# Weighted values in a fused attention block: full-width matmuls with zeros, or matmuls of 64 feature columns

## The chip, the cores and the metric

The kernel runs on the 8 cores of one Trainium2 chip, each with an eighth of the tokens and no talk between cores. The metric is the device time in microseconds of the slowest core; lower is better.

## What is computed

Input is x of 4 x 8192 tokens with 1024 features. With LN a layer norm without gain and bias, the reference is

```
x = x + LN(attention(LN(x)))
x = x + LN(ffn(LN(x)))
```

The attention runs over the 16 heads of one and the same token, not over tokens: q = x Wq + bq; a latent of 256 features, x Wdown + bdown, gives keys and values by Wup; then

```
att = softmax(einsum('bthd,btgd->bthg', q, k) / 8)     # 16 x 16 per token
out = einsum('bthg,btgd->bthd', att, v)                # 64 features per head
attention = out.reshape(B, T, 1024) @ Wout + bout
```

(apply_rope is written with the token as its position and turns q and k of one token alike, so their products are unchanged; the kernel leaves it out.) The ffn is silu(x Wg) * (x Wu) times Wd with 3072 hidden features and integer weights scaled by 1/127.

## The kernel before

Each core has 4096 tokens in 8 tiles of 512. A first phase does the attention of all tiles and writes x1 to memory; a second phase does the ffn with all its weights in SBUF. The change touches the first phase only.

In a tile the tokens are taken in 64 groups of 8. For a group, the 128 partitions (or columns) of a score matrix stand for 16 heads x 8 tokens: heads of even number and their 8 tokens are the first 64 (r = 0), odd heads the last 64 (r = 1). `scores` (L604) multiplies q and k of a group to a 128 x 128 matrix, with 8 more rows that mask all pairs of different tokens; `exps` on ScalarE takes the exponential, `turn` (L616) transposes it on TensorE, `turned` (L934) copies it to SBUF as PT. `attend(n)` then handles 8 groups: the weighted sum of the values goes to PSUM bank B_O, the row sums, by matmuls with ones (L638, L639), to bank B_Z. `over_z` on ScalarE forms 1 / sum by logarithm and exponential (L799, L801), and `output` on VectorE (L946) multiplies and writes aoT, 8 chunks of 128 features by tokens: partitions 0 to 63 are the features of an even head, 64 to 127 those of an odd one. `wout` (L584, L586) is the output projection; L584 and L567 are bias matmuls on 33 partitions.

The stationary side of the product is vz: for a group j, 128 partitions (key head and token) by 64 value features. In the kernel before, the values of group j stand in columns 64 + 128 j to 128 + 128 j of vz, with 64 columns of zeros before and after. L630 takes the columns [values, zeros], L632 the columns [zeros, values]; the two accumulate into the same 128 partitions of PSUM, so that the products of even heads come out on the lower 64 partitions and those of odd heads on the upper 64. The zeros are written once, at L950.

The values reach vz by memory: `turn_v` in SyncE's program writes 256 tokens to v_d (L281), waits, and reads them back in 16 transfers, one per head (L291), into 8 partitions each. SyncE issues these in one queue with the loads of x (L272, L297) and, at the end, of the weights of the second phase (L326, L332).

The order of work is written out by hand: a tile has 16 slots; in slot s TensorE does the scores of four groups, a piece of the dense work of this and the next tile (`dense`: projections, transposes, output projection), then `turn` in odd and `attend` in even slots, and another dense piece. The other engines run through the same slots. PSUM banks 5 to 7 are a ring for the dense work (RING). In the start-up VectorE does the statistics of the first tile, `ln1` (L860, L861, L864), the two memsets, and then its first copies `xp` (L880), for which TensorE's transposes (L517) wait; the latent matmuls (L529) follow. GpSimd (POOL) finishes the layer norms and issues the casts of the second phase's weights to memory (L417).

Of the kernel before, what the change touches and what calls it, by code (L numbers as in the profile page):

```python
# [27 lines left out]
NG = NT // 8  # L28
# [16 lines left out]
SB1 = {}  # L45
# [20 lines left out]
def build_program():  # L66
# [26 lines left out]
    with ExitStack() as st:  # L93
# [12 lines left out]
        ps = st.enter_context(nc.psum_tensor("ps", [128, 8, 512], F32)).ap()  # L106
        psb = ps.rearrange("p b f -> p (b f)").bitcast(BF16).rearrange("p (b f) -> p b f", b=8)

        def region(table, name, dt=BF16):
            off, n = table[name]  # L110
            a = arena[:, off // 2:(off + n) // 2]
            return a if dt == BF16 else a.bitcast(dt)
# [13 lines left out]
        lat = region(SB1, "lat").rearrange("p (k n) -> p k n", k=2)  # L126
        vtm = region(SB1, "vtm").rearrange("p (s d) -> p s d", s=4)

        vz = region(SB1, "vz")
        P = region(SB1, "P").rearrange("p (q g e) -> p q g e", q=4, g=4)  # L130
        PT = region(SB1, "PT").rearrange("p (o g r e) -> p o g r e", o=2, g=8, r=2)
        rz = region(SB1, "rz", F32).rearrange("p (o n) -> p o n", o=2)
# [39 lines left out]
        v_zero, v_bn, v_bo = sem("v_zero"), sem("v_bn"), sem("v_bo")  # L172
# [16 lines left out]
        B_S, B_T, B_O, B_Z, B_RING = 0, 2, 3, 4, 5  # L189
# [69 lines left out]
        def sp_program(e):  # L259
# [14 lines left out]
            def turn_v(t, half):  # L274

                n = 2 * t + half
                e.wait_ge(v_v, 2 * n + 2)
                e.wait_ge(a_v, 2 * n + 2)
                if n > 0:
                    e.wait_ge(s_vz, 256 * n)  # L280
                e.dma_start(v_d[256 * half:256 * (half + 1), :].rearrange("(s p) d -> p s d", p=128),  # L281
                            vtm[:, 2 * half:2 * half + 2, :]).then_inc(s_vs, 16)
                e.wait_ge(s_vs, 16 * (n + 1))
                if t > 0:
                    e.wait_ge(p_av, 8 * (t - 1) + 4 * half + 4)
                for g in range(H):
                    p0 = (g % 2) * 64 + (g // 2) * 8
                    src = v_d.rearrange("(j t) (g d) -> g t j d", t=8, g=H)[g, :, 32 * half:32 * half + 32, :]
                    dst = vz[p0:p0 + 8, 64 + 4096 * half:64 + 4096 * (half + 1)].rearrange(
                        "p (j e) -> p j e", e=128)[:, :, 0:64]  # L290
                    e.dma_start(dst, src).then_inc(s_vz, 16)  # L291

            def load_xr(t, s):
# [10 lines left out]
                load_xin(0, s)  # L304
            load_xin(1, 0)
            load_xin(1, 1)
            e.wait_ge(v_zero, 1)
            for T in range(-1, TILES):
                if T >= 0:
                    turn_v(T, 1)  # L310
# [160 lines left out]
        def pe_program(e):  # L471
# [147 lines left out]
            def attend(n):  # L619
                if not 0 <= n < NO * TILES:  # L620
                    return
                t, o = divmod(n, NO)
                if o % 4 == 0:
                    e.wait_ge(s_vz, 256 * (2 * t + o // 4 + 1))
                if n >= 1:
                    e.wait_ge(v_o, n)
                e.wait_ge(v_pt, n + 1)
                for g in range(8):
                    j = 8 * o + g
                    e.matmul(ps[:, B_O, g * 64:(g + 1) * 64], vz[:, 64 + 128 * j:192 + 128 * j],  # L630
                             PT[:, n % 2, g, 0, :], start=True, stop=False)
                    mm = e.matmul(ps[:, B_O, g * 64:(g + 1) * 64], vz[:, 128 * j:128 * j + 128],  # L632
                                  PT[:, n % 2, g, 1, :], start=False, stop=True)
                mm.then_inc(p_av, 1)

                if n >= 1:
                    e.wait_ge(a_lnz, n)
                e.matmul(ps[:, B_Z, :], c_ones[:, 64:192], PT[:, n % 2, :, 0, :], start=True, stop=False)  # L638
                e.matmul(ps[:, B_Z, :], c_ones[:, 0:128], PT[:, n % 2, :, 1, :], start=False,  # L639
                         stop=True).then_inc(p_z, 1)  # L640
# [49 lines left out]
            for u in range(TILES):  # L690
                e.wait_ge(v_xp2, 4 * (u + 1))
                for m in range(24):
# [4 lines left out]
                    for k in range(8):  # L697
                        mm = e.matmul(ps[:, m % 2, :], wg[:, k, m * 128:(m + 1) * 128], xT2[:, k, :],  # L698
                                      start=(k == 0), stop=(k == 7))
# [155 lines left out]
        def dve_program(e):  # L855
# [91 lines left out]

            for s in range(SUB):
                ln1(0, s)
            e.memset(vz, 0.0).then_inc(v_zero, 1)  # L950
            e.memset(bo[0:64, :], 0.0).then_inc(v_zero, 1)
            e.wait_ge(s_const, 128)
            e.wait_ge(a_bq, 1)
# [2 lines left out]
            for n in range(-SLOTS, SLOTS * TILES + 5):  # L956
                T, s = divmod(n, SLOTS)
                if T == -1 and s == 2:
                    e.wait_ge(s_bvo, 32)
                    e.wait_ge(v_zero, 2)  # L960
                    e.tensor_copy(bo[0:1, :], rows).then_inc(v_bo, 1)
                    e.wait_ge(v_bo, 1)
                    e.tensor_tensor(bo[32:33, :], rows, bo[0:1, :], ALU.subtract).then_inc(v_bo, 1)
                rowmax(n + 1)
                if s % 2 == 1:
                    output((n - 3) // 2)
                dense(T, s, 0, xp, no_part, keys, queries, values, no_part)
                if s % 2 == 1:
                    turned((n - 1) // 2)
                if s % 4 == 1:  # L970
                    ln1(T + 2, s // 4)
                dense(T, s, 1, xp, no_part, keys, queries, values, no_part)
                if s in (0, 4):
                    projected(T - 1, 2 + s // 4)
                elif s in (8, 12):
                    projected(T, s // 4 - 2)
# [130 lines left out]
```

## Time and profile before

| | |
|---|---|
| time, median of 3 runs | 1706.67 us (1703.85 to 1707.28) |
| profiled execution, its own time | 1709.19 us |
| its span on the slowest core | 1707.6 us (other cores from 1689.4) |
| mean granted clock of TensorE | 0.971 to 0.978 of full speed |
| first phase, to the first ffn matmul | about 689 us |
| second phase | about 1018 us |
| busy in the span: TensorE, VectorE, ScalarE, GpSimd | 1522.8, 696.1, 580.4, 286.5 us |

The profile is of one execution on the slowest core. Times count from its first instruction. PE is TensorE's matmuls and PEld its weight loads, DVE is VectorE, ACT ScalarE, POOL GpSimd, SPq the queue of SyncE; "arena" is the one SBUF tensor in which vz and nearly all else lies, "ps" all of PSUM. A matmul's duration includes its way through the array, so in a stream the distance from start to start tells its cost.

### The profile page before, as it was taken

What the parts mean: (1) busy time and instruction counts of PE and PEld (TensorE: products, weight loads), DVE (VectorE), ACT (ScalarE), POOL (GpSimd) and SP (SyncE); (2) the same over time, 40 slices, a digit from 0 to 9 for tenths busy, and PEclk for the clock granted to TensorE, in tenths of its full rate; (3) what the DMA queues carried; (4) which work ended last, traced back from release to release, by engine and by line L of the source; (5) the groups of instructions that cost most, each with busy time, mean ns of one, the idle gap of its engine ahead of it and who ended that gap; (6) DMA issues with size and microseconds to landing.
All of it is one profiled execution on the core that took longest, in us unless ns stands there. A gap on an engine that the chain in (4) does not pass through costs nothing.

```text
span 1707.6 us, 25917 instructions; the slowest of 8 cores (1689.4 to 1707.6 us)
## 1 busy us (share of the span) xinstructions
PE 1522.8 (89%) x8800; PEld 731.4 (43%) x8800; DVE 696.1 (41%) x1092; ACT 580.4 (34%) x1171; POOL 286.5 (17%) x511
## 2 busy tenths in 40 slices
PE   0487898988989872999999999999999999999997
PEld 0243444444444440444444444444444444444443
DVE  1664777767767641223214224214223223223212
ACT  1264767667676651211112112111111211211111
POOL 1112343343434343001001001001001001001000
PEclk9998999999999996899999999999999999999999
DMA  9464577677774777501201201202102202102101
GB/s 154 101 105 116 151 172 138 181 148 158 189 131 148 154 226 275 197 1 62 87 1 62 87 1 67 83 1 75 74 1 74 75 1 75 74 1 75 50 1 62
DMA packets 114429, 163.53 MB, mean 96 GB/s; under 512 B 71997, under 2 KB 73021, under 8 KB 113598
## 3 DMA queue, kind: packets, MB, share of 16 engines
q1 hardware_dynamic: 105022, 120.45, 22.4%
q0 software_dynamic: 9280, 41.42, 13.9%
q8 instruction: 75, 1.23, 0.3%
q14 instruction: 52, 0.43, 0.1%
HBM read 144.55 MB, written 60.82 MB: 120 GB/s over the span
## 4 chain that ended last, share of the span: by engine, by line
PE 72%; SPq 7%; DMA 6%; DVE 6%; issue 4%; POOL 3%; ACT 1%; DVEq 0%; POOLq 0%; ACTq 0%
PE ps L698 20%; PE ps L709 19%; PE ps L684 19%; SPq L291 4%; DMA arena<-x 4%; PE ps L553 3%; PE ps L586 2%; DMA v_d<-arena 2%; SPq L332 1%; DVE stat L860 1%; DVE stat L861 1%; PE ps L529 1%; PE ps L569 1%; POOL arena L429 1%; PE ps L666 1%
## 5 line engine op out<-in xcount | busy, mean ns | idle before, releaser
L698 PE MATMUL ps<-arena 128*128 128x512 bf16 x1536 | 364.5, 380 | 1.0 <-DVE arena L988 1.0
L709 PE MATMUL ps<-arena 128*128 128x512 bf16 x1536 | 363.3, 379 | 0.0
L684 PE MATMUL ps<-arena 128*128 128x512 bf16 x1536 | 336.3, 379 | 0.0
L1015 DVE SCALAR_TENSOR_TENSOR arena<-ps,arena 128x512 bf16<-128x512 f32 x192 | 132.7, 691 | 498.1 <-PE ps L709 498.1
L843 ACT ACTIVATE arena<-ps 128x512 bf16<-128x512 f32 x192 | 114.4, 596 | 505.8 <-PE ps L698 505.8
L403 POOL TENSOR_SCALAR stat<-stat 128x1 f32<-128x1 f32 x128 | 29.6, 231 | 1307.3 <-DVE stat L864 1305.3
L698 PEld LDWEIGHTS ps<-arena 128*128 128x128 bf16 x1536 | 150.5, 98 | 183.2 <-issue 3.0
L709 PEld LDWEIGHTS ps<-arena 128*128 128x128 bf16 x1536 | 150.4, 98 | 181.9 <-issue 1.1
L684 PEld LDWEIGHTS ps<-arena 128*128 128x128 bf16 x1536 | 149.4, 98 | 176.3
L788 ACT ACTIVATE arena<-ps,ngmax 128x128 bf16<-128x128 f32 x512 | 145.5, 368 | 61.2 <-DVE ngmax L925 61.2
L553 PE MATMUL ps<-arena 128*128 128x512 bf16 x512 | 127.7, 396 | 21.9 <-ACT arena L750 21.2
L586 PE MATMUL ps<-arena 128*128 128x512 bf16 x512 | 128.7, 397 | 0.0
L833 ACT ACTIVATE arena<-arena,stat 128x1024 f32<-128x1024 f32 x32 | 36.7, 1148 | 248.5 <-POOL stat L407 248.5
L860 DVE BATCH_NORM_STATS2 stat<-arena 128x6 f32<-128x512 f32 x96 | 66.4, 691 | 90.6 <-DMA arena<-x 56.4
L925 DVE TENSOR_REDUCE ngmax<-ps 128x4 f32<-128x512 f32 x128 | 88.0, 687 | 35.4 <-PE ps L604 33.0
L553 PEld LDWEIGHTS ps<-arena 128*128 128x128 bf16 x512 | 49.1, 101 | 77.7 <-issue 32.8
L429 POOL TENSOR_TENSOR arena<-arena 128x1024 f32<-128x1024 f32 x32 | 75.2, 2349 | 38.7 <-DMA arena<-x 33.2
L405 POOL TENSOR_TENSOR stat<-stat,mhalf 128x1 f32<-128x1 f32 x128 | 74.1, 579 | 19.6 <-POOL stat L403 0.9
L1002 DVE SCALAR_TENSOR_TENSOR arena<-ps,stat,arena 128x1024 f32<-128x1024 f32 x32 | 41.1, 1284 | 83.9 <-ACT arena L833 83.9
L586 PEld LDWEIGHTS ps<-arena 128*128 128x128 bf16 x512 | 46.3, 101 | 64.9 <-issue 22.7
L825 ACT ACTIVATE arena<-arena,stat 128x1024 bf16<-128x1024 f32 x32 | 39.7, 1241 | 100.3 <-POOL stat L407 71.1
L517 PE MATMUL ps<-c_ident,arena 128*128 128x128 bf16 x256 | 19.7, 230 | 59.2 <-ACT arena L734 30.7
(67 smaller groups left out, 1394.2 us busy)
## 6 DMA issues: line engine op xcount, KB each, us to landing
arena<-x SPq DMA_DIRECT2D x64, 512.0 KB, 5.5
arena<-x_d SPq DMA_DIRECT2D x64, 512.0 KB, 5.0
x_d<-arena POOLq DMA_DIRECT2D x32, 512.0 KB, 4.9
y<-arena SPq DMA_DIRECT2D x32, 512.0 KB, 2.7
v_d<-arena SPq DMA_DIRECT2D x16, 512.0 KB, 7.1
arena<-v_d SPq DMA_DIRECT2D x256, 32.0 KB
arena<-wg_b SPq DMA_DIRECT2D x3, 2048.0 KB, 21.6
arena<-wu_b SPq DMA_DIRECT2D x3, 2048.0 KB, 24.8
```

The lines of the kernel that those rows point to most:

```text
L405: e.tensor_tensor(s4[:, 14:15], s4[:, 13:14], mhalf, ALU.pow).then_inc(g_pow, 1)
L429: e.tensor_tensor(xr[:, n % 3, :], xr[:, n % 3, :], xm[:, n % 2, :], ALU.add).then_inc(g_x1, 1)
L553: mm = e.matmul(ps[:, b, :], wq[:, k, c * 128:(c + 1) * 128], xT[:, k, :], start=(k == 0), stop=(k == 7))
L586: mm = e.matmul(ps[:, b, :], aoT[:, c, s * 128:(s + 1) * 128], wo[:, c, half * 512:(half + 1) * 512], start=False, stop=(c == 7))
L684: mm = e.matmul(ps[:, b, :], hb[:, k, s * 128:(s + 1) * 128], wd[:, k, half * 512:(half + 1) * 512], start=(k == 0), stop=(k == 23))
L698: mm = e.matmul(ps[:, m % 2, :], wg[:, k, m * 128:(m + 1) * 128], xT2[:, k, :], start=(k == 0), stop=(k == 7))
L709: mm = e.matmul(ps[:, 2 + m % 2, :], wu[:, k, m * 128:(m + 1) * 128], xT2[:, k, :], start=(k == 0), stop=(k == 7))
L788: ex = e.activation(P[:, n % 4, g, :], ps[:, B_S + n % 2, g * 128:(g + 1) * 128], AF.Exp, bias=ngmax[:, j:j + 1])
L843: e.activation(hb[:, m, :], ps[:, m % 2, :], AF.Silu, scale=QSCALE).then_inc(a_silu, 1)
L860: e.bn_stats(s4[:, 0:6], first)
L925: e.tensor_reduce(ngmax[:, 4 * i:4 * i + 4], ps[:, B_S + n % 2, :].rearrange("p (g e) -> p g e", g=4), AX.X, ALU.max, negate=True).then_in ...
L1015: e.scalar_tensor_tensor(hb[:, m, :], ps[:, 2 + m % 2, :], QSCALE, hb[:, m, :], ALU.mult, ALU.mult).then_inc(v_h, 1)
```

## The change

vz loses its zeros: the values of group j stand in 64 columns from 64 j, and only 4096 columns of the region are used. Each of the two matmuls of a group loads these 64 columns as its stationary side and writes only 64 partitions of PSUM, the lower ones for even heads (PT[..., 0, :]) and the upper ones for odd heads (PT[..., 1, :]); neither accumulates. The transfers of L291 write contiguous rows. The memset of vz is gone, with SyncE's wait for it; one memset, of the bias rows, remains.

```diff
--- before.py
+++ after.py
@@ -126,7 +126,7 @@
         lat = region(SB1, "lat").rearrange("p (k n) -> p k n", k=2)
         vtm = region(SB1, "vtm").rearrange("p (s d) -> p s d", s=4)
 
-        vz = region(SB1, "vz")
+        vz = region(SB1, "vz")[:, 0:NG * 64]
         P = region(SB1, "P").rearrange("p (q g e) -> p q g e", q=4, g=4)
         PT = region(SB1, "PT").rearrange("p (o g r e) -> p o g r e", o=2, g=8, r=2)
         rz = region(SB1, "rz", F32).rearrange("p (o n) -> p o n", o=2)
@@ -286,8 +286,7 @@
                 for g in range(H):
                     p0 = (g % 2) * 64 + (g // 2) * 8
                     src = v_d.rearrange("(j t) (g d) -> g t j d", t=8, g=H)[g, :, 32 * half:32 * half + 32, :]
-                    dst = vz[p0:p0 + 8, 64 + 4096 * half:64 + 4096 * (half + 1)].rearrange(
-                        "p (j e) -> p j e", e=128)[:, :, 0:64]
+                    dst = vz[p0:p0 + 8, 2048 * half:2048 * (half + 1)].rearrange("p (j e) -> p j e", e=64)
                     e.dma_start(dst, src).then_inc(s_vz, 16)
 
             def load_xr(t, s):
@@ -304,7 +303,6 @@
                 load_xin(0, s)
             load_xin(1, 0)
             load_xin(1, 1)
-            e.wait_ge(v_zero, 1)
             for T in range(-1, TILES):
                 if T >= 0:
                     turn_v(T, 1)
@@ -627,10 +625,10 @@
                 e.wait_ge(v_pt, n + 1)
                 for g in range(8):
                     j = 8 * o + g
-                    e.matmul(ps[:, B_O, g * 64:(g + 1) * 64], vz[:, 64 + 128 * j:192 + 128 * j],
-                             PT[:, n % 2, g, 0, :], start=True, stop=False)
-                    mm = e.matmul(ps[:, B_O, g * 64:(g + 1) * 64], vz[:, 128 * j:128 * j + 128],
-                                  PT[:, n % 2, g, 1, :], start=False, stop=True)
+                    e.matmul(ps[0:64, B_O, g * 64:(g + 1) * 64], vz[:, 64 * j:64 * j + 64],
+                             PT[:, n % 2, g, 0, :], start=True, stop=True)
+                    mm = e.matmul(ps[64:128, B_O, g * 64:(g + 1) * 64], vz[:, 64 * j:64 * j + 64],
+                                  PT[:, n % 2, g, 1, :], start=True, stop=True)
                 mm.then_inc(p_av, 1)
 
                 if n >= 1:
@@ -947,7 +945,6 @@
 
             for s in range(SUB):
                 ln1(0, s)
-            e.memset(vz, 0.0).then_inc(v_zero, 1)
             e.memset(bo[0:64, :], 0.0).then_inc(v_zero, 1)
             e.wait_ge(s_const, 128)
             e.wait_ge(a_bq, 1)
@@ -957,7 +954,7 @@
                 T, s = divmod(n, SLOTS)
                 if T == -1 and s == 2:
                     e.wait_ge(s_bvo, 32)
-                    e.wait_ge(v_zero, 2)
+                    e.wait_ge(v_zero, 1)
                     e.tensor_copy(bo[0:1, :], rows).then_inc(v_bo, 1)
                     e.wait_ge(v_bo, 1)
                     e.tensor_tensor(bo[32:33, :], rows, bo[0:1, :], ALU.subtract).then_inc(v_bo, 1)
```

## Rows read from the trace of the kernel before

**Rows 1.** The page, its first line.

```profile
span 1707.6 us, 25917 instructions; the slowest of 8 cores (1689.4 to 1707.6 us)
```

**Rows 2.** Stages: window, length, busy us (instructions) per engine, clock, DMA share, GB/s.

```profile
390.00:460.00 70.00, 61.58 (x492) 32.63 (x490) 49.62 (x80) 48.38 (x114) 26.72 (x39) 0.98 0.74 160
...
700.00:1707.00 1007.00, 998.57 (x4793) 459.33 (x4791) 276.74 (x430) 184.02 (x250) 63.19 (x180) 1.00 0.13 48
```

**Rows 3.** Chain of waits from 572 us on: start us, us, what.

```profile
572.57 10.16 DMA v_d<-arena
...
646.20 16.54 DMA arena<-x
...
696.68 1.73 PE ps L709 x8
```

**Rows 4.** Chain of waits, 140 to 572 us: first and last of 26 pieces of L638.

```profile
161.73 0.22 PE ps L638
...
565.95 0.22 PE ps L638
```

**Rows 5.** SyncE's issues in order of time, the write L281 of two tiles.

```profile
299.00 0.38 SPq L281 DMA_DIRECT2D v_d<-arena  x1
...
508.61 0.38 SPq L281 DMA_DIRECT2D v_d<-arena  x1
```

**Rows 6.** All engines, start-up: start us, us, instruction, [idle before it <- releaser].

```profile
42.56 3.73 SPq L272 DMA_DIRECT2D arena<-x  x2
...
44.65 1.24 ACT L734 ACTIVATE arena<-arena,stat 128x1024 bf16<-128x1024 f32 x1 [2.16 <-POOL stat L407]
44.68 6.94 DVE L950 MEMSET arena<- 128x8256 bf16 x1 [1.67 <-issue]
51.88 1.34 DVE L951 MEMSET arena<- 64x1536 bf16 x1 [0.26 <-issue]
...
54.02 1.87 PE L517 MATMUL ps<-c_ident,arena 128*128 128x128 bf16 x16 [21.26 <-DVE arena L880]
...
56.60 0.68 DVE L860 BATCH_NORM_STATS2 stat<-arena 128x6 f32<-128x512 f32 x1
...
57.04 1.44 PE L529 MATMUL ps<-arena 128*128 128x512 bf16 x3 [1.16 <-DVE arena L880]
```

**Rows 7.** DMA issues at 42 to 62 us and in the whole span: KB each, us to landing.

```profile
arena<-x SPq DMA_DIRECT2D x2, 512.0 KB, 9.0
...
arena<-wq_r POOLq DMA_DIRECT2D x1, 2048.0 KB, 41.0
```

**Rows 8.** VectorE in order of time, the first keys.

```profile
64.96 0.76 DVE L889 TENSOR_SCALAR arena<-ps,c_bias 64x512 bf16<-64x512 f32 x1 [4.01 <-PE ps L542]
```

**Rows 9.** TensorE's matmuls of one step, first of 16 and the one behind them.

```profile
403.04 0.19 PE L630 MATMUL ps<-arena 128*128 128x64 bf16 x1
...
403.51 0.38 PE L638 MATMUL ps<-arena,c_ones 128*128 128x512 bf16 x1
```

**Rows 10.** Weight loads of L630: ns min/median/max, first and last start.

```profile
L630 PEld LDWEIGHTS ps<-arena x512: 95/98/152, 109.5 to 640.4; 128*128 128x128 bf16 x171
```

**Rows 11.** TensorE's matmuls around one on 33 partitions.

```profile
457.74 0.59 PE L569 MATMUL ps<-arena 128*128 128x512 bf16 x2
458.26 0.39 PE L567 MATMUL ps<-arena,c_two 33*128 33x512 bf16 x1
458.58 0.60 PE L569 MATMUL ps<-arena 128*128 128x512 bf16 x2
```

**Rows 12.** DMA packets of 430 to 500 us, by size.

```profile
DMA packets 10874, 11.20 MB, mean 160 GB/s; under 512 B 8720, under 2 KB 8720, under 8 KB 10768
```

**Rows 13.** SyncE's issues of L291 in tiles 0 and 1.

```profile
109.55 33.52 SPq L291 DMA_DIRECT2D arena<-v_d  x16
...
163.00 8.40 SPq L291 DMA_DIRECT2D arena<-v_d  x16
```

**Rows 14.** TensorE, the step that waited for them.

```profile
146.02 0.21 PE L630 MATMUL ps<-arena 128*128 128x64 bf16 x1 [7.97 <-DMA arena<-v_d]
```

## Prediction, made before the changed kernel was run

> **What bounds the kernel now.** I read the page first, then the stages, then the chain of waits, then single instructions. The page gives the span, 1707.6 us [rows 1]. The stages say that it holds two different programs: from 700 us on TensorE is busy 998.57 us of 1007 at full clock, and no line of the change runs there; in an attention tile of 70 us it is busy about 61.6, so some 8 us per tile are waits [rows 2]. So the change can act in two places: the start-up, and the attention tiles as far as they set the end.
>
> How far they do is read in the chain. It leaves TensorE for good at 572.57 us, where the values of the last tile are written to memory; from there it runs through that write (10.16 us), SyncE's issues of the turned values and of the second phase's weights, and a load of x that starts at 646.20 (16.54 us), to the first ffn matmuls before 696.68 [rows 3]. What an attention product costs after 572.57 us is hidden behind this. Before it, the chain passes through a product of values (seen by its ones-matmul L638) 26 times between 161.73 and 565.95 us: 2 times in tile 0, then 5, 3, 2, 4, 5 and 5 in tiles 1 to 6 [rows 4]. Where the count is 2 to 4, the chain runs for a while through the turning of the values instead (the write L281, the issues of L291, a load of x). With or without this detour a tile takes the same time, (508.61 - 299.00) / 3 = 69.9 us from write to write [rows 5], so TensorE's own path must lie close behind it; a slower product would bring it forward. So for a loss I count 5 in each of six tiles, with tile 0's two 32 in all; for a gain 26.
>
> **The start-up: the zeroing goes.** VectorE zeroes all of vz at 44.68 us for 6.94 us and then the bias rows at 51.88 for 1.34; the first copy out of PSUM follows at once, then TensorE's next transposes at 54.02 and the latent matmuls at 57.04 [rows 6]. TensorE had been idle 21.26 us, waiting for that copy. Without L950 the short memset stands where the long one stood: 51.88 - 44.68 = 7.20 us earlier, and so does all behind it. What else could hold the next steps? The last of the four normalised sub-tiles is ready at 44.65 + 1.24 = 45.89 us, and the transposes would now want it at 54.02 - 7.20 = 46.82: in time. Of the weights on POOL's queue wq, the first large one wanted, lands 41.0 us after its issue in the first microseconds [rows 7], before even the latent matmuls would run: in time. One load would be late: x for the next tile, issued at 42.56 us, takes about 9.0 us [rows 6, 7], so until 51.6; its statistics ran at 56.60 and would be wanted at 49.40. VectorE would stand 2.2 us, but behind these statistics and two small row operations it was idle 4.01 us [rows 8]; without that cover the gain would be 5.0. Upward: the long memset itself began 1.67 us after VectorE was free, for no reason that the row names; if the short one need not wait so, the gain is up to 8.8. I take 7.2, bounds 5.0 and 8.8. SyncE's wait for the zeroing goes too; it held back only SyncE's later issues, which wait for values of the first tile anyway.
>
> **The products.** Before, group g takes two matmuls of 64 columns of probabilities, each with a full 128x128 weight load, half of it zeros, accumulated over 128 partitions. After, there are again two per group, 16 per step, with the same 64 columns moving; only the stationary side is halved and the output goes to one half of the partitions. The trace shows what sets the pace: 403.04 to 403.51 for 16, that is 29.2 ns each, and the weight loads, 98 ns long each, are pipelined behind that [rows 9, 10]. The moving side is unchanged, so the matmuls need not get shorter: 0 by this count.
>
> What the trace shows of a narrower use of the array is the bias matmul on 33 partitions, between full ones. A matmul of 512 columns takes 1.73 / 8 = 0.216 us in the stream [rows 3]. Two of them start at 457.74, so L567 was due at 458.17; it starts at 458.26, and the next full one 0.32 later where 0.216 would do [rows 11]. So going to another shape of the array costs 0.09 us and coming back 0.10, because the next weights are not taken in ahead. Nothing in this trace uses fewer than 128 columns; the 33-row matmul is the nearest row, and I take its price: 0.2 us for each step of 16 matmuls, which all have one width, so one entry and one exit. The Trainium skill, page "TensorEngine Tiling (Array Packing)", Key Properties, has the same for any such mode: changing the tiling mode, and not merely the tile, drains the engine; by that rule the entry and exit apply to columns as to rows and the sum stays as below, and if only rows cost something, it would be -7.2.
>
> Bounds of this cost per step: below, lower and upper halves could run beside each other, which would at best halve the 0.47 us (-0.23, with entry and exit -0.03, without them -0.23). Above, a narrow weight load may not be pipelined as the full one is: two in flight give 98 / 2 = 49 ns per matmul, +0.32 us; none ahead gives 98 ns, +1.1 us.
>
> The value taken gives 26 x 0.2 = 5.2 to 32 x 0.2 = 6.4 us, mid 5.8. What the products delay further on (L638, ScalarE's logarithm, VectorE's L946, the output projection) is in the chain's count already.
>
> **The turned values.** Each of L291's 32 transfers per tile has its source in runs of 128 bytes as before; the destination loses its gaps. In one tile 8,720 packets under 512 B are counted, about 256 for each of these 32 DMAs [rows 12]: one per 128-byte run. As the source keeps its runs, I take the same number, the same issue time, and 0.
>
> **Sum.** -7.2 + 5.8 = -1.4 us: 1709.19 to 1707.8 for the profiled execution (its span of 1707.6 and 1.6 around it). The median, 1706.67, lies 2.5 below that execution; I keep the distance: 1705.3. A measurement of this kernel tells about 0.2% (3.4 us) from no change, so this is "the same". Its own range: with 5.0 to 8.8 at the start and 0.12 to 0.33 us per step, 1702 to 1709.
>
> **Rivals.**
> 1. *The narrow weight loads set the pace (slower, 0.35).* One mechanism: in the step of 16, each narrow load holds its matmul back. For it: each load lasts 98 ns against 29 ns of matmul, so all depends on their pipelining, and the 33-row case shows that it can stop. Against it: a half-width load has less to bring. At 49 ns the step costs 0.32 + 0.2 = 0.52 us; 32 of them 16.6; sum +9.4: 1716. At 58 ns, twice the present pace, 0.46 + 0.2 = 0.66, 21.1, sum +14: 1721. It decides from 0.33 us per step on ((7.2 + 3.4) / 32), that is from 37 ns per matmul. The Trainium skill, page "TensorE: Matmul & The Clock Gate", sections on LDWEIGHTS and Fast Weight Load, speaks for it: the fast load wants a full 128-column weight, and a plain one takes its columns / 1.2 ns, an estimate of 53 ns for 64; the sum by it would be +12 (1718). The Trainium skill's page "TensorEngine Tiling (Array Packing)", Restrictions, also excludes the fast load under column tiling. The trace of before can show neither.
> 2. *No entry or exit, or the halves overlap (faster, 0.20).* For it: the two matmuls of a group touch different columns of the array and different partitions of PSUM. Against it: the 33-row matmul [rows 11]. Without entry and exit and at the same pace, -7.2: 1699.5; overlapping with them, -7.2 - 26 x 0.03 = -8: 1698.7; with both, -13.2: 1693.5.
> 3. *The contiguous destination helps the transfers (faster, 0.07).* SyncE issues the 16 transfers of a half in 8.40 us where nothing holds it, but in 33.52 us in tile 0 [rows 13]; TensorE then stands 7.97 us for them [rows 14]. With fewer packets this wait could go, up to -8 us on top of -1.4, 1697; and less in the other tiles. Against it: the source's runs.
>
> **How the numbers follow.** Forecast 0.38 (same), rival 1 0.35 (slower), rivals 2 and 3 0.27 (faster). The range must reach into both signs: down to 1697, which leaves out the full overlap without entries and the best of rival 3 (about 0.06), up to 1721, the double pace, which leaves out loads that are not pipelined at all (98 ns: 1.3 us per step, +34) and what lies near it (about 0.12).
>
> **What would show it.** L950 gone, the first copy L880 at about 46.0 (51.88 + 1.34 - 7.20), L529 at about 49.8 and everything to 100 us 7.2 earlier. In a step: the first narrow matmul 0.09 later than due, L638 0.10 after the last one's turn, spacing of 29 ns between: step time about 0.67 us instead of 0.47. A spacing of 49 or more is rival 1; pairs that start together, or no gap at L638, rival 2. The tile's period (69.9 us here) would rise by about 1 us. L291's packets: still about 256 per transfer. The second phase should keep its length. I am wrong if the spacing moves or if the period stays at 69.9.

## The result, and the profile after

| | before | after |
|---|---|---|
| median of 20 runs each, us | 1707.31 | 1704.65 |
| ratio of the times, 95% interval | | 0.9971 (0.9962 to 0.9980) |
| profiled span, slowest core, us | 1707.6 | 1703.1 |
| cores of that execution, us | 1689.4 to 1707.6 | 1683.3 to 1703.1 |
| mean granted clock by core | 0.971 to 0.978 | 0.967 to 0.973 |

The change makes the kernel faster by 0.29%, which is 5.0 us of 1707.3 (3.4 to 6.5). Seven of the 20 executions after ran with a lower granted clock on one die; the ratio leaves them out and the median does not (without them it is 1703.76). So the ratio is what counts here and below, and a difference between two kernels is told as the difference of their ratios.

The page after, to be held against [rows 1], and two of its stages against [rows 2]:

```profile
span 1703.1 us, 25915 instructions; the slowest of 8 cores (1683.3 to 1703.1 us)
...
DMA packets 114429, 163.53 MB, mean 96 GB/s; under 512 B 71997, under 2 KB 73021, under 8 KB 113598
```

```profile
453.00:523.00 70.00, 61.92 (x519) 31.28 (x516) 51.12 (x83) 49.76 (x119) 26.73 (x39) 1.00 0.74 160
...
700.00:1703.00 1003.00, 994.01 (x4772) 457.29 (x4770) 276.17 (x429) 182.81 (x248) 63.19 (x180) 1.00 0.13 47
```

A tile still has some 62 us of TensorE in 70. The second phase is as long as it was: 1703.1 - 684.80 = 1018.3 us after and 1707.6 - 689.26 = 1018.3 before (both starts are in the chains below).

The start-up in order of time, against [rows 6]:

```profile
41.54 15.53 SPq L272 DMA_DIRECT2D arena<-x  x3
...
42.61 1.34 DVE L948 MEMSET arena<- 64x1536 bf16 x1 [0.26 <-issue]
43.88 1.21 DVE L878 COPY arena<-ps 128x1024 bf16<-128x1024 bf16 x2
43.98 1.24 ACT L732 ACTIVATE arena<-arena,stat 128x1024 bf16<-128x1024 f32 x1 [2.52 <-POOL stat L405]
44.75 1.87 PE L515 MATMUL ps<-c_ident,arena 128*128 128x128 bf16 x16 [12.79 <-DVE arena L878]
47.77 4.98 PE L527 MATMUL ps<-arena 128*128 128x512 bf16 x16 [1.16 <-DVE arena L878]
50.11 0.69 DVE L858 BATCH_NORM_STATS2 stat<-arena 128x6 f32<-128x512 f32 x1 [2.70 <-DMA arena<-x]
```

The latent matmuls start at 47.77 instead of 57.04. The short memset begins 0.26 us after VectorE is free; the 1.67 us that stood ahead of the long one did not come back.

One step of products, TensorE's matmuls in order of time, against [rows 9] (the pairs between are left out):

```profile
443.48 1.90 PE L584 MATMUL ps<-arena 128*128 128x512 bf16 x8
...
445.31 0.22 PE L628 MATMUL ps<-arena 128*64 128x64 bf16 x1
445.32 0.22 PE L630 MATMUL ps<-arena 128*64 128x64 bf16 x1
445.37 0.20 PE L628 MATMUL ps<-arena 128*64 128x64 bf16 x1
445.37 0.20 PE L630 MATMUL ps<-arena 128*64 128x64 bf16 x1
...
445.56 0.20 PE L628 MATMUL ps<-arena 128*64 128x64 bf16 x1
445.56 0.20 PE L630 MATMUL ps<-arena 128*64 128x64 bf16 x1
445.69 0.39 PE L636 MATMUL ps<-arena,c_ones 128*128 128x512 bf16 x1
```

This is the reading on which most hangs. The lower matmul (L628) and the upper one (L630) of a group start within 10 ns of each other, and the pairs follow at 31 ns: (445.56 - 445.37) / 6. At this pace 16 matmuls take 8 x 0.031 = 0.25 us; here it is 0.28 from 445.31 to 445.59, since the first pair stands alone for 0.06, and before it was 0.47. On either side a gap stands: the eight of L584 end their turn at 443.48 + 8 x 0.216 = 445.21 and the first narrow one starts at 445.31; the last pair is through at 445.59 and L636 starts at 445.69. From due time to L636 it is 0.48 us, against 0.47 before.

The weight loads, against [rows 10], are longer although they are half as wide, a median of 113 ns for 98, but the loads of a group start together as well, here those of the first group:

```profile
L628 PEld LDWEIGHTS ps<-arena x512: 106/113/159, 101.3 to 638.6; 128*64 128x64 bf16 x171
...
445.31 0.11 PEld L628 LDWEIGHTS ps<-arena 128*64 128x64 bf16 x1 [0.42 <-issue]
445.31 0.11 PEld L630 LDWEIGHTS ps<-arena 128*64 128x64 bf16 x1
```

SyncE's issues of the turned values in tiles 0 and 1, the step that waited for them, and the packets of a tile, against [rows 13], [rows 14] and [rows 12]:

```profile
100.99 32.07 SPq L290 DMA_DIRECT2D arena<-v_d  x16
...
154.92 8.22 SPq L290 DMA_DIRECT2D arena<-v_d  x16
```

```profile
137.68 0.23 PE L628 MATMUL ps<-arena 128*64 128x64 bf16 x1 [7.81 <-DMA arena<-v_d]
```

```profile
DMA packets 10877, 11.21 MB, mean 160 GB/s; under 512 B 8720, under 2 KB 8720, under 8 KB 10771
```

In length none of these has changed. The chain, too, has the form of [rows 3], some 5 us earlier; it passes through a step of products (seen by L636) 23 times, where it was 26 [rows 4]:

```profile
567.68 10.81 DMA v_d<-arena
...
641.16 16.80 DMA arena<-x
...
684.80 3.57 PE ps L696 x8
```

The first ffn matmuls, 684.80 here, are these of the chain before:

```profile
689.26 3.57 PE ps L698 x8
```

**Where the time went, over all cores.** One core of one execution is a poor witness, since the cores differ by 20 us. So I measured the same marks on each of the eight: the first latent matmul; the first write of values; from there to the first write of tile 1 (tile 0's length); the mean length of tiles 1 to 6, from write to write; from the last write to the first ffn matmul (the tail). Means over the eight cores of the profiled executions, in us:

| kernel | latent | first write | tile 0 | a tile (cores) | tail | ffn starts |
|---|---|---|---|---|---|---|
| before | 56.1 | 89.6 | 68.2 | 68.21 (67.56 to 68.75) | 92.0 | 680.5 |
| after | 47.4 | 80.8 | 69.2 | 68.53 (67.94 to 69.32) | 92.2 | 674.8 |

The start gives -8.8 at the first write. Tile 0 takes back 1.0, the six tiles 6 x 0.32 = 1.9, the tail 0.2; the ffn starts 5.7 earlier, close to the 5.0 by the ratio. The experiments had to say which of these differences are the change's and which are scatter.

### The profile page after: what moved, and what is told of

Same layout as the page of the kernel before. It is cut to its first block, busy times and chain, and to the rows that moved or that the text cites. A ratio compares the mean times of both kernels' runs of the same rounds, so it can differ in the third digit from the quotient of the medians.

```text
span 1703.1 us, 25915 instructions; the slowest of 8 cores (1683.3 to 1703.1 us)
## 1 busy us (share of the span) xinstructions
PE 1525.6 (90%) x8800; PEld 719.0 (42%) x8800; DVE 689.3 (40%) x1091; ACT 580.0 (34%) x1171; POOL 286.4 (17%) x511
## 2 busy tenths in 40 slices
DMA packets 114429, 163.53 MB, mean 96 GB/s; under 512 B 71997, under 2 KB 73021, under 8 KB 113598
## 4 chain that ended last, share of the span: by engine, by line
PE 71%; DMA 8%; SPq 7%; DVE 5%; issue 4%; POOL 3%; ACT 2%; DVEq 0%; POOLq 0%; ACTq 0%
PE ps L696 20%; PE ps L707 19%; PE ps L682 19%; SPq L290 4%; DMA arena<-x 4%; DMA v_d<-arena 3%; PE ps L551 3%; PE ps L584 2%; SPq L330 1%; DVE stat L858 1%; DVE stat L859 1%; POOL arena L427 1%; PE ps L567 1%; PE ps L527 1%; PE ps L664 1%
## 5 line engine op out<-in xcount | busy, mean ns | idle before, releaser
L584 PE MATMUL ps<-arena 128*128 128x512 bf16 x512 | 131.2, 403 | 0.0
L584 PEld LDWEIGHTS ps<-arena 128*128 128x128 bf16 x512 | 46.8, 102 | 66.7 <-issue 25.3
L999 DVE SCALAR_TENSOR_TENSOR arena<-ps,stat,arena 128x1024 f32<-128x1024 f32 x32 | 41.1, 1284 | 83.2 <-ACT arena L831 83.2
L896 DVE TENSOR_SCALAR arena<-ps,c_bqs 64x512 bf16<-64x512 f32 x64 | 48.3, 755 | 56.3 <-PE ps L551 55.2
```

The lines of the kernel that those rows point to most:

```text
L584: mm = e.matmul(ps[:, b, :], aoT[:, c, s * 128:(s + 1) * 128], wo[:, c, half * 512:(half + 1) * 512], start=False, stop=(c == 7))
```

## Experiments

**1. Which part brings the gain?** Four kernels. The zeroing kept, with narrow matmuls:

```diff
 after.py
@@ sp_program
             load_xin(1, 1)
+            e.wait_ge(v_zero, 1)
@@ dve_program
+            e.memset(region(SB1, "vz"), 0.0).then_inc(v_zero, 1)
             e.memset(bo[0:64, :], 0.0).then_inc(v_zero, 1)
...
-                    e.wait_ge(v_zero, 1)
+                    e.wait_ge(v_zero, 2)
```

> The changed kernel with VectorE's memset of the whole vz region (8256 columns) and SyncE's wait for it put back in their old place. Theory 1 (the whole gain is the start-up): first latent matmul back at about 57 us, time within 0.1% of before (ratio 0.999 to 1.001). Theory 2 (the narrow products give part of the gain): ratio at or below 0.998.

The kernel before, with its zeroing moved ahead of the first statistics, where VectorE waits for x:

```diff
 before.py
+            e.memset(vz, 0.0).then_inc(v_zero, 1)
             for s in range(SUB):
                 ln1(0, s)
-            e.memset(vz, 0.0).then_inc(v_zero, 1)
```

> The kernel before, whole, with only the memset of vz moved ahead of the first layer norm statistics, into the 24 us in which VectorE waits for x. Theory 1: first latent matmul at 47 to 48 us, ratio 0.996 to 0.998, the same gain as the change without any narrow matmul. Theory 2: about half of it or less (ratio 0.998 to 1.000).

The narrow matmuls on values that keep their gaps in SBUF:

```diff
 after.py
-        vz = region(SB1, "vz")[:, 0:NG * 64]
+        vz = region(SB1, "vz")[:, 64:64 + NG * 128].rearrange("p (j e) -> p j e", e=128)
-                    dst = vz[p0:p0 + 8, 2048 * half:2048 * (half + 1)].rearrange("p (j e) -> p j e", e=64)
+                    dst = vz[p0:p0 + 8, 32 * half:32 * half + 32, 0:64]
-                    ... vz[:, 64 * j:64 * j + 64],
+                    ... vz[:, j, 0:64],
```

> The changed kernel with the values left at a spacing of 128 columns (64 unused, never zeroed), so that the turned values are written with gaps as before. If the contiguous destination is worth nothing: ratio equal to the changed kernel's, 0.996 to 0.998, and the same count of packets. If the transfers profit from contiguous rows: 1 to 3 us slower than the changed kernel, issues of the 16 transfers longer.

The eight lower matmuls of a step first, then the eight upper ones:

```diff
 after.py, attend
                 for g in range(8):
                     j = 8 * o + g
                     e.matmul(ps[0:64, B_O, ...], ..., PT[:, n % 2, g, 0, :], start=True, stop=True)
+                for g in range(8):
+                    j = 8 * o + g
                     mm = e.matmul(ps[64:128, B_O, ...], ..., PT[:, n % 2, g, 1, :], start=True, stop=True)
```

> The changed kernel with the 16 matmuls of a step in another order: first the 8 onto the lower 64 partitions, then the 8 onto the upper. If neighbouring matmuls on different halves overlap and those on one half don't: the step takes some 0.25 us more (16 x about 30 ns instead of 8 x 31), the tile period of an undisturbed core rises from 68.3 by about 1.2 us, and the time by some 6 us, ratio 1.000 to 1.002. If the pairs' common start in the trace is only how it is recorded: no difference, ratio 0.996 to 0.998.

| kernel | ratio (95%) | latent | first write | tile 0 | a tile (cores) | tail |
|---|---|---|---|---|---|---|
| zeroing_kept | 1.0009 (0.9999 to 1.0019) | 55.7 | 89.2 | 68.8 | 68.69 | 91.9 |
| zeroing_first | 0.9965 (0.9949 to 0.9982) | 47.5 | 82.0 | 68.1 | 68.11 | 91.8 |
| narrow_with_gaps | 0.9960 (0.9945 to 0.9975) | 46.9 | 81.2 | 67.5 | 68.16 | 92.3 |
| halves_in_turn | 0.9998 (0.9976 to 1.0019) | 47.2 | 81.3 | 68.9 | 69.59 (69.25 to 69.90) | 92.4 |

VectorE and TensorE at the start with the zeroing kept, and then with it first in the kernel before:

```profile
44.41 6.94 DVE L949 MEMSET arena<- 128x8256 bf16 x1 [1.67 <-issue]
...
56.76 1.86 PE L528 MATMUL ps<-arena 128*128 128x512 bf16 x4 [1.16 <-DVE arena L879]
```

```profile
2.86 6.94 DVE L948 MEMSET arena<- 128x8256 bf16 x1 [2.86 <-issue]
...
42.74 1.34 DVE L951 MEMSET arena<- 64x1536 bf16 x1 [0.26 <-issue]
```

The zeroing accounts for the whole gain. With it kept, the latent matmul is back at 56.76 on the slowest core and the gain is gone: 1.0009 - 0.9971 = 0.0038, 6.5 us. With it merely moved to where nothing waits for it, full-width matmuls and zeros in place, the kernel is as fast as after. Narrow matmuls are not needed for the gain, and by the comparison of zeroing_kept with before they cost between nothing and 0.2% when they come alone. The contiguous destination does nothing: with gaps there are 71,997 packets under 512 B, as without, and the ratio is the same within its interval.

The order in the fourth kernel shows the overlap by taking most of it away. The step as it ran there (its core 5):

```profile
444.34 1.90 PE L584 MATMUL ps<-arena 128*128 128x512 bf16 x8
446.17 0.34 PE L628 MATMUL ps<-arena 128*64 128x64 bf16 x5
446.33 0.22 PE L632 MATMUL ps<-arena 128*64 128x64 bf16 x1
446.35 0.20 PE L628 MATMUL ps<-arena 128*64 128x64 bf16 x1
...
446.44 0.32 PE L632 MATMUL ps<-arena 128*64 128x64 bf16 x5
446.70 0.39 PE L638 MATMUL ps<-arena,c_ones 128*128 128x512 bf16 x1
```

Five lower ones run alone, the last three lower and the first three upper ones beside each other, and five upper ones alone. From due time (446.07) to the ones-matmul it is 0.63 us instead of 0.48, 0.15 more. Eight steps make 1.2 us a tile; measured, 69.59 - 68.53 = 1.06 in the mean and 65.09 - 64.03 = 1.06 in the shortest tile of any core, and 0.0027 of the ratio, some 4.6 us (the two intervals just overlap). So these steps are indeed on the path that sets the end, at close to full price: had the narrow matmuls cost what was forecast, 0.2 us a step, it would have shown.

**2. Does the overlap hold for long matmuls?** The ones-matmuls, too, can go to a half each:

```diff
 after.py, attend
-                e.matmul(ps[:, B_Z, :], c_ones[:, 64:192], PT[:, n % 2, :, 0, :], start=True, stop=False)
-                e.matmul(ps[:, B_Z, :], c_ones[:, 0:128], PT[:, n % 2, :, 1, :], start=False, ...
+                e.matmul(ps[0:64, B_Z, :], c_ones[:, 64:128], PT[:, n % 2, :, 0, :], start=True, stop=True)
+                e.matmul(ps[64:128, B_Z, :], c_ones[:, 64:128], PT[:, n % 2, :, 1, :], start=True, ...
```

> The changed kernel with the two ones-matmuls of a step made narrow too: 64 columns of ones onto the lower, then onto the upper 64 partitions, each its own group. If two matmuls of 512 columns on different halves overlap: 0.43 us per step becomes about 0.22, ending 0.2 us earlier; with 26 steps on the chain about 5 us less than the changed kernel, ratio about 0.994, period of an undisturbed core about 67.3. If they don't overlap: as the changed kernel, 0.997.

Measured 0.9952 (0.9936 to 0.9969), 0.0019 below after, some 3 us; the two intervals overlap. The end of a step (its core 1):

```profile
439.80 0.20 PE L630 MATMUL ps<-arena 128*64 128x64 bf16 x1
439.83 0.38 PE L636 MATMUL ps<-arena,c_ones 128*64 128x512 bf16 x1
439.83 0.38 PE L637 MATMUL ps<-arena,c_ones 128*64 128x512 bf16 x1
```

Both start at 439.83, without a gap behind the products. Two matmuls of 512 columns run in the time of one. The shortest tile of any core went from 64.03 to 62.42 us, 1.6 us or 8 x 0.20, which is 0.216 for the matmul saved. The mean tile went from 68.53 to 67.83 only: less than half of it arrives. That other waits of the tile come forward is likely and was not traced.

**3. What makes the cores' tiles differ?** The shortest tile is 63.96 us before and 64.03 after, the mean over 68. POOL's casts of the second phase's weights run in every tile but the last and use the DMA engines that also carry the values' 128-byte runs: in tiles 2 to 7 the write of the first half of the values, 512 KB, takes 8.4 us in the mean over the cores before (7.9 after), at times far more. Here is one, SyncE's queue of after; L290 waits for the write and starts 13.3 us behind it:

```profile
220.61 0.38 SPq L281 DMA_DIRECT2D v_d<-arena  x1
...
233.90 6.14 SPq L290 DMA_DIRECT2D arena<-v_d  x11
```

If the casts waited until a tile's values are turned, the turning would run undisturbed. I tried this after and before the change:

```diff
 after.py / before.py, gp_program
                 ln1(T + 2, 0)
-                if T >= 1:
-                    add_x1(T - 1, 3)
                 if 0 <= T < NCAST:
-                    e.wait_ge(p_T, 8 * T + 1)
+                    e.wait_ge(s_vz, 256 * (2 * T + 2))
                     cast(T)
+                if T >= 1:
+                    add_x1(T - 1, 3)
```

> The changed kernel in which GpSimd issues the cast of the second phase's weights only when the turned values of the tile's second half have landed, and ahead of its work on the last sub-tile of the tile before. Theory (part of the start-up's gain was lost because the cast's transfers hold up the write and the reading back of the values): SyncE's 16 issues in tile 0 fall from 32 to about 9 us, TensorE's wait of 7.8 us in tile 0 goes, writes of the values fall from 9 to 13 us to about 3, all periods near 68.3; 8 to 18 us less than the changed kernel, ratio 0.987 to 0.992. Rival (something else held those tiles): ratio 0.997.

> The kernel before with the same later cast. If the cast explains why only about 5 of the start-up's 9 us reached the end: the distance between this kernel and the changed one with the later cast is the full 9 us (0.5 to 0.55%), ratio about 0.993 to 0.997. If the cast has nothing to do with it: the distance stays at about 5 us (0.3%).

And all that looked good until then together, with the bias rows' memset moved ahead of the statistics:

```diff
 after.py + cast_after_turn + ones_narrow
+            e.memset(bo[0:64, :], 0.0).then_inc(v_zero, 1)
             for s in range(SUB):
                 ln1(0, s)
-            e.memset(bo[0:64, :], 0.0).then_inc(v_zero, 1)
```

> The changed kernel with narrow ones-matmuls, the later cast, and the remaining memset of the bias rows ahead of the first statistics. Sum of the parts: 5 us (ones), 8 to 18 us (cast), 1.3 us (memset) under the changed kernel: ratio 0.983 to 0.989. Less than the sum if the tiles are then held by VectorE, ScalarE or GpSimd instead of TensorE.

| kernel | ratio (95%) | tile 0 | a tile (cores) | first write, tiles 2 to 7 |
|---|---|---|---|---|
| cast_after_turn | 1.0000 (0.9989 to 1.0010) | 57.8 | 70.78 (68.13 to 73.23) | 3.8 |
| before_cast_after_turn | 1.0023 (1.0012 to 1.0034) | 56.9 | 70.24 | 3.7 |
| combined | 0.9978 (0.9968 to 0.9988) | 56.4 | 70.46 (69.08 to 72.82) | |

The expectation was missed. Tile 0 lost its wait, 11 us, and the writes took 3.8 us, as they should (but in tile 1, where tile 0's cast now falls, the first one went from 3.0 to 7.8). But the other tiles got 2 us longer in the mean. The wait stands on POOL ahead of add_x1 and of the norms that TensorE's projections need (its core 3, POOL and then TensorE):

```profile
332.81 0.59 POOL L415 DMA_DIRECT2D wg_b<-wg_r  x1 [14.84 <-DMA arena<-v_d]
```

```profile
344.97 3.57 PE L551 MATMUL ps<-arena 128*128 128x512 bf16 x8 [9.47 <-ACT arena L748]
```

POOL stood 14.84 us, then TensorE 9.47. It was my mistake not to ask what is queued behind the new wait. What the pair does tell is the change's own effect, once more: 1.0000 against 1.0023, 3.9 us faster. The 9 us that were expected of this pair did not come, so it gives no sign that the casts swallow the rest of the start-up's gain. The combined kernel is slower than ones_narrow alone, and its tiles are as long as those of cast_after_turn.

Delaying only the first cast keeps the gain of tile 0 without that price:

```diff
 after.py, gp_program
                 if 0 <= T < NCAST:
+                    if T == 0:
+                        e.wait_ge(s_vz, 512)
                     e.wait_ge(p_T, 8 * T + 1)
                     cast(T)
```

> The changed kernel with one wait more: in tile 0 alone GpSimd issues its cast only when the turned values of the second half have landed; in the other tiles it is as before. The earlier try delayed GpSimd's layer norm work in every tile by 12 to 15 us and TensorE stood 5 to 9 us for it; in tile 0 it took 11 us off. If these two effects are all: SyncE's 16 issues in tile 0 about 8.5 us instead of 32, TensorE's wait of 7.8 us gone, 9 to 11 us under the changed kernel, ratio about 0.991. If the DMA queues only move the wait: ratio 0.996 to 0.997.

Measured 0.9919 (0.9891 to 0.9946), 0.0052 below after, 8.9 us; tile 0 went from 69.2 to 58.4 us. SyncE's 16 issues of its second half (its core 2) take 9.03 us instead of 32.07:

```profile
99.55 0.38 SPq L281 DMA_DIRECT2D v_d<-arena  x1
...
103.85 9.03 SPq L290 DMA_DIRECT2D arena<-v_d  x16
```

The same with ones_narrow and the bias rows' memset first:

> The changed kernel with the later first cast, the narrow ones-matmuls and the bias rows' memset ahead of the first statistics. Sum of the parts: 9 to 11 us, 3.3 us (as measured for the narrow ones), 1.3 us under the changed kernel: ratio 0.987 to 0.989. If the slowest cores are held by the casts' traffic anyway: 0.990 to 0.993.

Measured 0.9900 (0.9883 to 0.9918), a median of 1693.2 us. The latent matmul stayed at 47.4 (47.5 without), so the moved memset gave nothing; the mean tile, 68.77 to 68.11, is the ones-matmuls' share. The sum of the parts (0.987 to 0.989) was not reached.

**4. The products by themselves.** To see what the narrow matmuls cost, the casts' scatter had to go altogether. In this pair POOL casts nothing in the tiles; it loads the second phase's weights at the end of the first phase straight from the integers, with the cast in the load, in place of SyncE's loads:

```diff
 before.py / after.py
@@ sp_program
-                    for i in range(NCAST):
-                        e.wait_ge(s_cast[i], 48)
-                    for i in range(3):
-                        e.dma_start(wg[...], wg_b...).then_inc(s_wg[i], 16)
...
@@ gp_program
-                if 0 <= T < NCAST:
-                    e.wait_ge(p_T, 8 * T + 1)
-                    cast(T)
+                if T == TILES - 1:
+                    e.wait_ge(p_q, 8 * TILES)
+                    e.wait_ge(p_v, 8 * TILES)
+                    for i in range(3):
+                        e.dma_start(wg[...], wg_r...).then_inc(s_wg[i], 16)
...
```

> The kernel before without the seven casts to memory during the tiles: GpSimd loads the second phase's weights straight from the integers, with the cast, at the end of the first phase. No such traffic in tiles 0 to 6. If the casts are what makes tiles longer on some cores: writes of the values about 3 us everywhere, no wait of 8 us in tile 0, all tile periods near 68.2 us on all cores, tile 7 begins 10 to 20 us earlier; the second phase begins later or waits for its weights (twice the bytes), so the total is open. Rival: periods stay at 69 to 70 on the slow cores.

> The changed kernel with the same direct load of the weights, to be compared with direct_before. If the start-up's gain is whole and was only thinned by the casts: the last tile begins 9.0 to 9.5 us earlier than in direct_before on every core, periods equal within 0.1 us (the narrow products cost or give nothing), and the time is 8 to 10 us (0.5 to 0.6%) less. If the narrow products cost something: the periods are longer by 0.2 us or more and the distance shrinks towards 5 us.

| kernel | ratio (95%) | median | latent | first write | tile 0 | a tile (cores) | tail | ffn starts |
|---|---|---|---|---|---|---|---|---|
| direct_before | 0.9811 (0.9792 to 0.9829) | 1678.0 | 56.6 | 89.9 | 56.3 | 66.32 (66.31 to 66.33) | 83.2 | 648.2 |
| direct_after | 0.9800 (0.9774 to 0.9825) | 1674.2 | 47.4 | 81.4 | 56.7 | 66.44 (66.43 to 66.45) | 86.5 | 644.3 |

All cores now have the same tile, to 0.02 us, and the two kernels can be held against each other. One tile of each, by the write of values in SyncE's queue, direct_before and then direct_after:

```profile
280.50 0.38 SPq L281 DMA_DIRECT2D v_d<-arena  x1
...
347.15 0.38 SPq L281 DMA_DIRECT2D v_d<-arena  x1
```

```profile
273.38 0.38 SPq L281 DMA_DIRECT2D v_d<-arena  x1
...
340.12 0.38 SPq L281 DMA_DIRECT2D v_d<-arena  x1
```

That is 66.65 and 66.74 us for this tile, 66.32 and 66.44 in the mean of six: the change costs 0.12 us a tile, 0.7 in six. Of this 0.43 stand in tile 1 alone (66.68 to 67.11), in which the granted clock of every core dips at about 185 us after the change (0.83 over 10 us on most) and stays at 1.00 in direct_before; the other five tiles are 0.03 to 0.08 us longer, or 0.01 a step. The pair's ledger in the profiled executions is -8.5 at the first write, +0.4 in tile 0, +0.7 in the tiles, +0.2 between the last tile's two writes, and +3.3 in the tail, together -3.9. The medians say -3.8; the ratios, 0.0011 apart, say -1.9 and don't tell the two kernels apart. One execution weighs in them: the four of direct_before lie at 1677.57 to 1678.34 us, and of the six of direct_after that the ratio takes five lie at 1673.35 to 1674.71 and one at 1687.05. The expectation of 8 to 10 us was missed either way. Both kernels beat every other here, by about 2% against before. From before to direct_before the ffn starts 32.3 us earlier: 11.9 in tile 0, 6 x 1.89 = 11.3 in the tiles and 8.8 in the tail, where the loads straight from the integers replace those of the cast weights. The casts in the tiles cost far more than the change could bring.

## Why the prediction missed the gain, point by point

The forecast was 1705.3 us, no measurable change; the measured median of 1704.65 lies beside it and inside the range. But the ratio says faster, 5.0 us, where the sum said 1.4 and called it the same. The size was off, and the near agreement of the medians is partly luck: by the ratio the forecast's 1706.67 would have become 1701.7. The prediction's own range for this sum, 1702 to 1709, does not follow from the bounds that it names, which give -8.8 + 26 x 0.12 to -5.0 + 32 x 0.33, or 1701 to 1712.

- **What bounds the kernel: right.** Two programs, the second untouched (1018 us both times); the chain leaves TensorE at the last write of values (567.68). The steps are on the path: halves_in_turn put 0.15 us into each and got 1.06 of 1.2 us a tile.
- **The start-up: right in mechanism, 1.6 us too small.** Forecast -7.2 with an upper bound of 8.8, "if the short one need not wait so". It need not: 0.26 instead of 1.67 us of idle time ahead of it gives 1.4 more. On the slowest core the latent matmul moved by 9.3 (57.04 to 47.77), of which about 0.6 is input that came earlier; the mean over the cores is 8.7, and 8.8 at the first write of values. The late x did come: VectorE stood 2.70 us for it at 50.11, and the cover of [rows 8] was enough. zeroing_kept and zeroing_first show that this is the whole gain.
- **The products: the step that failed.** "So going to another shape of the array costs 0.09 us and coming back 0.10" held to 0.01 us, at 445.21 to 445.31 and 445.59 to 445.69. The Trainium skill, page "TensorEngine Tiling (Array Packing)", Key Properties, states that changing the tiling mode, and not just the tile, drains the engine. The trace agrees so far as a gap of 0.10 us stands at each such change, for 64 columns as for 33 rows, and none between the halves. What failed is the 0 that stood beside it, "the matmuls need not get shorter". They don't, but two run at a time, and the 0.47 us became 0.28. The term was 0.2 us a step, 26 to 32 times, 5.8 us; measured is 0.48 - 0.47 = 0.01 us in the step and 0.12 us / 8 = 0.015 in the direct pair (0.01 in five of its six tiles), 0.7 us in six tiles. The prediction's own sign says the same: "I am wrong if the spacing moves or if the period stays at 69.9", and instead of 29 ns between all there are pairs at 31, and the longest mean tile of a core is 69.32. The bound "which would at best halve the 0.47 us (-0.23, with entry and exit -0.03)" was the right row; I chose the value by the 33-row matmul, which stands alone between full ones and so shows the entry and exit but can't show what two halves do beside each other. The Trainium skill, page "TensorE: Matmul & The Clock Gate", Part 3, "The mechanism", has tiles of the array overlap, and its figure, of four row tiles, puts their starts about 4 ns apart. The trace agrees for two column halves, with 0 to 10 ns.
- **Rival 1, the narrow loads set the pace: fell.** The loads are longer, 113 ns for 98, but they and their matmuls follow at 31 ns a pair, 15.5 ns each, where 49 or 58 were priced. The estimate of 53 ns that the same page's figure for a plain load gave is not borne out as a pace.
- **Rival 2 is what came**, in the form "overlapping with them": -8 us, 1698.7, with a chance of 0.20 for the group. Of its two halves, the absence of an entry and exit is refuted.
- **Rival 3 and the turned values:** 8,720 small packets per tile as forecast, 8.22 us of issues for 8.40, and tile 0's stall 7.81 for 7.97. narrow_with_gaps, equal to after, closes it. first_cast_later shows what does make that stall: the casts beside the transfers.
- **The sum with the measured terms** is -8.8 + 0.7 = -8.1, and 5.0 was measured. Some 2 to 3 us are left (8.1 - 5.0, and 8.8 - 6.5 against zeroing_kept, which has the same products). In the profiled executions they stand in tile 0 (+1.0, where the direct pair has +0.4) and in the tiles (+1.9, where it has +0.7), and in both, a core's tile varies by more than 1 us with the casts. In the direct pair, part of the gain goes in the tail instead (+3.3). How much of the rest is the chance of which core is slowest stays open.

## What to carry to other kernels

Before narrowing matmuls to half the columns, ask whether both halves of the array can be given work in turn, one matmul to each: that is what pays for the 0.2 us of changing the array's shape twice. Price a change by all it takes away; here a 7 us memset in the start-up was worth everything and could have been moved to an idle place without touching a matmul. And when tiles of one program differ between cores by more than the effect sought, take away what makes them differ (here the casts) before measuring.

## What the runs showed of the hardware that was not expected

- **Two column halves run side by side even at 64 columns a matmul**, pairs 31 ns apart, and at 512 columns, where both start at the same time (439.83). The order in the program decides: alternating, 16 take 0.28 us with the first pair's longer stand; eight and eight, 0.15 us longer.
- **Coming to a narrow shape and going back costs about 0.10 us each**, the same as for 33 rows [rows 11]; narrow ones-matmuls behind narrow products follow without a gap (439.80 to 439.83).
- **Casting transfers on POOL's queue stretch the small ones beside them.** 16 issues of 32 KB in 128-byte runs take 6 to 10 us without casts in the tiles, and 32 and 34 in tile 0 on the slowest cores of after and before. The first write of 512 KB in tiles 2 to 7 takes 3.1 us without casts in the tiles, 8 in the mean with them, and up to 13.3; the second one, 3.0 to 5.6 in the mean with them, suffers less.
- **The granted clock in the tail.** In the last tile, where little dense work surrounds the steps, it was lower with narrow products. TensorE, core 7 of direct_before and then of direct_after, in the first 40 us after the last write (columns as in [rows 2]):

```profile
565.00:585.00 20.00, 16.03 (x138) 8.63 (x138) 9.18 (x16) 11.17 (x31) 9.68 (x10) 0.91 0.50 149
585.00:605.00 20.00, 14.64 (x148) 8.52 (x146) 11.75 (x21) 12.63 (x39) 14.78 (x17) 0.92 0.54 119
```

```profile
558.00:578.00 20.00, 17.28 (x124) 8.10 (x125) 7.80 (x14) 10.27 (x29) 9.17 (x9) 0.74 0.53 142
578.00:598.00 20.00, 14.71 (x138) 7.83 (x137) 11.81 (x21) 12.79 (x38) 12.22 (x16) 0.83 0.49 112
```

In the first of these windows all eight cores have 0.91 to 1.00 before and 0.74 to 0.77 after. In stretches of 2 us the clock of core 7 of direct_after goes down to 0.50 and up to 1.00, so the mean of 0.75 is about half the time at 1.2 GHz and half at 2.4. The tail is 3.3 us longer.

The other kernels show the same and tell the narrow matmuls from the memset and the earlier start. In the 40 us after the last write the mean clock of the eight cores is 0.90 to 0.95 in all four kernels with full-width products (before, zeroing_first, before_cast_after_turn, direct_before) and 0.74 to 0.82 in all ten with narrow ones. zeroing_kept, with the zeroing of before, has 0.79, and halves_in_turn, with little overlap, 0.81; lowest are the three whose ones-matmuls are narrow too, 0.74 to 0.77. So the lower clock goes with the narrow matmuls. That it makes the tail longer is argued: in the kernels with casts the tail is 92.0 and 92.2 us, hidden behind SyncE's chain, and it shows only in the direct pair.
